# Three inputs of the state scan as TensorE products with diagonals of B, and the output stage in another order

## What was changed

Way G is replaced by a way p: GpSimd scales the identity by B, which gives a diagonal matrix for each of the tile's four blocks of 128 positions, and TensorE multiplies the turned dt*u by it, in place of the transpose. Three states (6, 8, 15) take this way instead of two (5, 9) of way G; ScalarE has 11 states instead of 12. |dt| is one ScalarE instruction of 1024 columns instead of two of 512. In the output stage the copy of the result out of PSUM moves from ScalarE to VectorE, one tile later, and VectorE's order within a tile changes.

```diff
--- before.py
+++ after.py
@@ -1060,6 +1060,7 @@
     NS, R, DIRS, T = 16, 8, 4, 512
     NT = L // T
     CH = T // P
@@ -1069,12 +1070,12 @@
     LAG = 6
     ROW_DT, ROW_B, ROW_C, ROWS = 0, 32, 64, 80
 
-    WAYS = "SVSSSGSSSGVSSSSS"
+    WAYS = "SVSSSSpSpSVSSSSp"
     by_scalar = [n for n in range(NS) if WAYS[n] == "S"]
-    by_pool = [n for n in range(NS) if WAYS[n] == "G"]
+    by_pool = [n for n in range(NS) if WAYS[n] == "p"]
     by_vector = [n for n in range(NS) if WAYS[n] == "V"]
     turned_ways = [n for n in range(NS) if WAYS[n] != "V"]
-    PER_S, PER_G, PER_V, PER_T = len(by_scalar), len(by_pool), len(by_vector), len(turned_ways)
+    PER_S, PER_P, PER_V, PER_T = len(by_scalar), len(by_pool), len(by_vector), len(turned_ways)
 
     def sb(name, shape, dt=F32):
         return es.enter_context(nc.sbuf_tensor("sc_" + name, shape, dt))
@@ -1091,7 +1092,7 @@
     xd = sb("xd", [ROWS, 2, T])
     BT = sb("BT", [P, 2, CH, NS])
     duT = sb("duT", [P, 2, CH, 2 * P])
-    bT_s, bT_g = sb("bT_s", [P, 2, CH, 2 * P]), sb("bT_g", [P, CH, 2 * P])
+    bT_s, diag = sb("bT_s", [P, 2, CH, 2 * P]), sb("diag", [P, 2, CH, P])
     dA = sb("dA", [P, ND, 2, T])
     h = sb("h", [P, NS, 2, T])
     Cb = sb("Cb", [P, NC, QS, T])
@@ -1123,7 +1124,7 @@
     dt_made, du_made = sem("dt_made"), sem("du_made")
     B_turned, BT_copied = sem("B_turned"), sem("BT_copied")
     du_turned, duT_copied = sem("du_turned"), sem("duT_copied")
-    bT_s_made, bT_g_made = sem("bT_s_made"), sem("bT_g_made")
+    bT_s_made, diag_made = sem("bT_s_made"), sem("diag_made")
     bT_turned = [sem(f"bT_turned{half}") for half in range(2)]
     B_spread, dBu_made = sem("B_spread"), sem("dBu_made")
     dA_made, hC_made, y_summed = sem("dA_made"), sem("hC_made"), sem("y_summed")
@@ -1260,19 +1261,20 @@
                                     Cb[:, piece % NC, n % QS, :].unsqueeze(1).to_broadcast([P, 2, T]), ALU.mult)\
               .then_inc(hC_made, 1)
 
-        def make_bT(tile, n):
-            wait(pool, duT_copied, tile.upto(2, 2))
+        def make_diag(tile, n):
+            at = by_pool.index(n)
             wait(pool, BT_copied, tile.upto(1, 1))
-            wait(pool, bT_turned[1], turned_before(tile, by_pool, n, 1))
-            nc.gpsimd.tensor_tensor(bT_g[:, :, :], duT[:, tile.j, :, :],
-                                    BT[:, tile.j, :, n:n + 1].to_broadcast([P, CH, 2 * P]), ALU.mult).then_inc(bT_g_made, 1)
+            wait(pool, bT_turned[1], turned_before(tile, by_pool, n, 2))
+            nc.gpsimd.tensor_tensor(diag[:, (tile.j * PER_P + at) % 2, :, :],
+                                    ident[:, :].unsqueeze(1).to_broadcast([P, CH, P]),
+                                    BT[:, tile.j, :, n:n + 1].to_broadcast([P, CH, P]), ALU.mult).then_inc(diag_made, 1)
 
         def body(tile):
             for n in range(NS):
                 weigh_by_C(tile, n)
                 there = ahead(tile, n + 4)
                 if there and there[1] in by_pool:
-                    make_bT(*there)
+                    make_diag(*there)
                 if tile.after() and n == 8:
                     make_du(tile.after())
 
@@ -1303,14 +1305,14 @@
             nc.scalar.activation(xd[:, tile.j, :], f_ps[0:ROWS, 0, :], ACT.Identity, bias=one_row[:, :])\
               .then_inc(xd_copied, 1)
 
-        def absolute(tile, half):
-            wait(act, dtraw_made, tile.upto(2, half + 1))
-            wait(act, dt_made, tile.upto(2, half - 1))
-            nc.scalar.activation(spl[:, half, :], f_ps[:, half, :], ACT.Abs).then_inc(absed, 1)
+        def absolute(tile):
+            wait(act, dtraw_made, tile.upto(2, 2))
+            wait(act, dt_made, tile.upto(2, 0))
+            nc.scalar.activation(spl[:, :, :], f_ps[:, :, :], ACT.Abs).then_inc(absed, 1)
 
         def softplus(tile, stage):
             if stage == 0:
-                wait(act, absed, tile.upto(2, 2))
+                wait(act, absed, tile.upto(1, 1))
                 nc.scalar.activation(spl[:, :, :], spl[:, :, :], ACT.Exp, scale=-1.0).then_inc(softplus_step, 1)
             else:
                 wait(act, softplus_step, tile.upto(2, 1))
@@ -1319,7 +1321,7 @@
         def copy_duT(tile, part):
             wait(act, du_turned, tile.upto(2, part + 1))
             wait(act, bT_s_made, tile.upto(PER_S, -PER_S))
-            wait(act, bT_g_made, tile.upto(PER_G, -PER_G))
+            wait(act, bT_turned[1], tile.upto(PER_T, -PER_T))
             nc.scalar.activation(duT[:, tile.j, part * 2:part * 2 + 2, :].rearrange("p c d -> p (c d)"),
                                  f_ps[:, part, :], ACT.Copy).then_inc(duT_copied, 1)
 
@@ -1343,7 +1345,7 @@
                                            scale=BT[:, tile.j, c, n:n + 1])
             ins.then_inc(bT_s_made, 1)
 
-        front = {2: (copy_xd,), 4: (lambda t: absolute(t, 0), lambda t: absolute(t, 1)),
+        front = {2: (copy_xd,), 4: (absolute,),
                  6: (lambda t: softplus(t, 0), lambda t: softplus(t, 1)),
                  12: (lambda t: copy_duT(t, 0),), 13: (lambda t: copy_duT(t, 1),)}
 
@@ -1382,7 +1384,7 @@
         def copy_BT(tile):
             wait(dve, B_turned, tile.upto(1, 1))
             wait(dve, bT_s_made, tile.upto(PER_S, -PER_S))
-            wait(dve, bT_g_made, tile.upto(PER_G, -PER_G))
+            wait(dve, diag_made, tile.upto(PER_P, -PER_P))
             nc.vector.tensor_copy(BT[:, tile.j, :, :],
                                   f_ps[:, 0, 0:CH * ROWS].rearrange("p (c r) -> p c r", r=ROWS)[:, :, ROW_B:ROW_B + NS])\
               .then_inc(BT_copied, 1)
@@ -1482,18 +1484,24 @@
             ins.then_inc(du_turned, 1)
 
         def turn_bT(tile, n):
+            wait(pe, duT_copied, tile.upto(2, 2))
             if WAYS[n] == "S":
                 at = by_scalar.index(n)
                 here = bT_s[:, (tile.j * PER_S + at) % 2, :, :]
                 wait(pe, bT_s_made, tile.upto(PER_S, at + 1))
             else:
-                here = bT_g[:, :, :]
-                wait(pe, bT_g_made, tile.upto(PER_G, by_pool.index(n) + 1))
+                at = by_pool.index(n)
+                wait(pe, diag_made, tile.upto(PER_P, at + 1))
             for half in range(2):
                 wait(pe, scanned[half], tile.upto(NS, n - 1))
+                channels = slice(half * P, (half + 1) * P)
                 for c in range(CH):
-                    ins = nc.tensor.transpose(b_ps[:, n % 2, half, c * P:(c + 1) * P],
-                                              here[:, c, half * P:(half + 1) * P], ident[:, :])
+                    to = b_ps[:, n % 2, half, c * P:(c + 1) * P]
+                    if WAYS[n] == "S":
+                        ins = nc.tensor.transpose(to, here[:, c, channels], ident[:, :])
+                    else:
+                        ins = nc.tensor.matmul(to, duT[:, tile.j, c, channels],
+                                               diag[:, (tile.j * PER_P + at) % 2, c, :], start=True, stop=True)
                 ins.then_inc(bT_turned[half], 1)
 
         def spread_B(tile, n):
@@ -1681,20 +1689,30 @@
             wait(dve, out_made, t.upto(1, 1 - J))
             nc.vector.tensor_tensor(vs[:, t.j, :, :], v[:, t.j, :, :], sz[:, t.j, :, :], ALU.mult).then_inc(vs_made, 1)
 
+        def copy_out(t):
+            wait(dve, out_made, t.upto(1, 1))
+            wait(dve, stored[t.j], t.loads() - 16)
+            nc.vector.tensor_copy(res[:, t.j, :, :], o_ps[:, t.j, :, :]).then_inc(res_made, 1)
+
         def body(t):
             norm_x(t)
+            if back(t, 1):
+                make_shift(back(t, 1))
             measure(t)
             wait(dve, measured, t.upto(1, 1))
+            if back(t, 3):
+                copy_out(back(t, 3))
+            average(t)
             if back(t, 2):
                 gate(back(t, 2))
-            average(t)
-            if back(t, 1):
-                make_shift(back(t, 1))
 
         for_tiles(dve, tiles, J, body, alone=2)
-        make_shift(Tile(tiles // J - 1, J - 1, J))
-        for j in (J - 2, J - 1):
-            gate(Tile(tiles // J - 1, j, J))
+        last = Tile(tiles // J - 1, J - 1, J)
+        make_shift(last)
+        copy_out(last.moved(-2))
+        for t in (last.moved(-1), last):
+            gate(t)
+            copy_out(t)
 
     @block.tensor
     def _(pe):
@@ -1767,11 +1785,6 @@
                                            scale=ln_w[:, half:half + 1], bias=ln_b[:, half:half + 1])
             ins.then_inc(v_made, 1)
 
-        def copy_out(t):
-            wait(act, out_made, t.upto(1, 1))
-            wait(act, stored[t.j], t.loads() - 16)
-            nc.scalar.activation(res[:, t.j, :, :], o_ps[:, t.j, :, :], ACT.Copy).then_inc(res_made, 1)
-
         def store(t):
             wait(act, res_made, t.upto(1, 1))
             act.dma_start(out.rearrange("y x c -> x y c")[columns(t), rows(t), :], res[:, t.j, :, :])\
@@ -1785,8 +1798,6 @@
                 normalize(back(t, 1))
             if back(t, 3):
```

(3 more changed lines are left out.)

## What the kernel has to compute

```python
# 4 directions, 256 channels, L = 65536 positions, 16 states n
delta = softplus(dts + bias)                      # dt
def step(h, inp):
    ut, dt, bt, ct = inp
    dA = exp(dt[..., None] * A4)
    h = dA * h + (dt * ut)[..., None] * bt[:, :, None, :]
    y = einsum('bkdn,bkn->bkd', h, ct)
# y = sum of the four directions, each put back in place, + u * D
y = (y - mu) * rsqrt(var + eps) * ln_w + ln_b
y = y * silu(z)
out = x + y @ W_out.T
```

## The kernel as it stood

| what | value |
| --- | --- |
| median of the runs | 27048.79 us |
| profiled execution, its own time | 27066.17 us |
| its span | 27064.5 us |
| granted TensorE clock, mean | 0.961 of full speed |
| busy, share of the span: TensorE / VectorE / ScalarE / GpSimd | 86% / 93% / 94% / 86% |
| scans, L1409 (VectorE) | 16256 in 19380.1 us, mean 1258 ns |
| weighing by C, L1259 (GpSimd) | 8192 in 19169.4 us, mean 2379 ns |
| decays, L1331 (ScalarE) | 16384 in 10667.5 us, mean 714 ns |
| scalings by B, L1342 (ScalarE) | 24576 in 10436.3 us, mean 500 ns |
| scalings by B, L1267 (GpSimd) | 1024 in 1958.3 us, mean 1912 ns |

### One profiled run, no edit

One profiled execution on the slowest core, in us unless ns is written; L12 is line 12 of the kernel. 1 busy time (PEld: TensorE's weight loads), 2 busy tenths in 40 slices (PEclk: granted clock), 3 DMA queues, 4 the chain that ended last, 5 costly groups with the idle time before them and its releaser, 6 DMA issues. The chain is left out here.

```text
span 27064.5 us, 569704 instructions
## 1 busy us (share of the span) xinstructions
PE 23280.6 (86%) x165188; PEld 18346.9 (68%) x165188; DVE 25056.8 (93%) x29020; ACT 25502.2 (94%) x51455; POOL 23169.8 (86%) x10977
## 2 busy tenths in 40 slices
PE   7998988888888888888888888888888888888887
PEld 4555457777777777777777776666666676767665
DVE  5776989999999999999999999999999999999985
ACT  6887579999999999999999999999999999999987
POOL 2111059999999999999999999999999999999984
PEclk8999999999999999999999999999999999999999
DMA  5111533333333333333333333333333333333347
GB/s 172 45 45 48 173 135 120 119 120 120 119 120 120 119 120 120 119 120 120 119 121 120 131 133 134 133 134 132 134 132 134 132 135 132 134 132 134 134 160 225
DMA packets 1633937, 3414.48 MB, mean 126 GB/s; under 512 B 262496, under 2 KB 854880, under 8 KB 1625576
## 3 DMA queue, kind: packets, MB, share of 16 engines
q1 hardware_dynamic: 1542632, 3210.00, 35.9%
q0 software_dynamic: 23552, 168.85, 1.5%
q10 hardware_dynamic: 67584, 33.56, 0.4%
HBM read 2890.26 MB, written 521.67 MB: 126 GB/s over the span
## 5 line engine op out<-in xcount | busy, mean ns | idle before, releaser
L1409 DVE TENSOR_TENSOR_SCAN sc_h<-sc_dA,sc_h,sc_b_ps 128x512 f32<-128x512 f32 x16256 | 19380.1, 1258 | 145.4 <-ACT sc_dA L1331 85.3
L1259 POOL TENSOR_TENSOR sc_hC<-sc_h,sc_Cb 128x1024 f32<-128x1024 f32 x8192 | 19169.4, 2379 | 260.1 <-DVE sc_h L1409 253.6
L1331 ACT ACTIVATE sc_dA<-sc_dt,sc_A 128x512 f32<-128x512 f32 x16384 | 10667.5, 714 | 0.0
L1342 ACT ACTIVATE sc_bT_s<-sc_duT,sc_BT 128x256 f32<-128x256 f32 x24576 | 10436.3, 500 | 231.3 <-PE sc_b_ps L1495 231.3
L1516 PE MATMUL sc_y_ps<-sc_ident,sc_hC 128*128 128x128 f32 x65536 | 8898.8, 283 | 1.7 <-POOL sc_hC L1259 1.2
L1495 PE MATMUL sc_b_ps<-sc_ident,sc_bT_s 128*128 128x128 f32 x49152 | 6761.1, 278 | 2339.7 <-ACT sc_bT_s L1342 1992.7
L1495 PEld LDWEIGHTS sc_b_ps<-sc_ident,sc_bT_s 128*128 128x128 f32 x49152 | 5386.4, 141 | 4261.3 <-issue 2659.4
L1516 PEld LDWEIGHTS sc_y_ps<-sc_ident,sc_hC 128*128 128x128 f32 x65536 | 7847.9, 147 | 2.3 <-POOL sc_hC L1259 1.8
L1267 POOL TENSOR_TENSOR sc_bT_g<-sc_duT,sc_BT 128x1024 f32<-128x1024 f32 x1024 | 1958.3, 1912 | 0.0
L1507 PE MATMUL sc_f_ps<-sc_xd,sc_by_rows 16*128 16x512 f32 x2048 | 1197.9, 665 | 822.2 <-DVE sc_dt L1379 821.4
L1495 PEld LDWEIGHTS sc_b_ps<-sc_ident,sc_bT_g 128*128 128x128 f32 x8192 | 1025.0, 157 | 826.8 <-DVE sc_h L1409 521.4
(11 more groups left out here) (162 smaller groups left out, 19103.4 us busy)
## 6 DMA issues: line engine op xcount, KB each, us to landing
sc_Cb<-C_scratch SPq DMA_DIRECT2D x4096, 512.0 KB, 3.6
sc_u<-u_scratch SPq DMA_DIRECT2D x512, 512.0 KB, 4.4
y_scratch<-sc_yo SPq DMA_DIRECT2D x512, 512.0 KB, 3.3
sc_yp<-y_scratch SPq DMA_DIRECT2D x256, 512.0 KB, 4.2
u_scratch<-cv_us POOLq DMA_DIRECT2D x32, 2048.0 KB, 6.5
u_scratch<-cv_uc POOLq DMA_DIRECT2D x32, 2048.0 KB, 6.5
ou_ya<-y_scratch SPq DMA_DIRECT2D x128, 512.0 KB, 4.0
ou_yb<-y_scratch SPq DMA_DIRECT2D x128, 512.0 KB, 4.9
```

The costliest lines, as they stand in the source:

```text
L1259: nc.gpsimd.tensor_tensor(hC[:, n % NH, :, :], h[:, n, :, :], Cb[:, piece % NC, n % QS, :].unsqueeze(1).to_broadcast([P, 2, T]), ALU.mult)\
L1331: ins = nc.scalar.activation(dA[:, n % ND, half, :], dt[:, tile.j, half, :], ACT.Exp, scale=A[:, tile.k, half, n:n + 1])
L1342: ins = nc.scalar.activation(bT_s[:, (tile.j * PER_S + at) % 2, c, :], duT[:, tile.j, c, :], ACT.Copy, scale=BT[:, tile.j, c, n:n + 1])
L1409: nc.vector.tensor_tensor_scan(tile.along(h[:, n, half, :]), tile.along(dA[:, n % ND, half, :]), tile.along(b_ps[:, n % 2, half, :]), star ...
```

## Expected

VectorE's work plus a longer wait before the copy of y was to bound the scan stage. 27049 + 330 (scan stage, 0.65 us x 512 tiles) - 30 (output stage) = 27350 us; predicted 27340 us, range 26900 to 27540.

## On the chip

Change in run time: +0.21%.

The changed kernel takes 27113.59 us (median of 13 runs, 27105.85 to 27122.77) where the kernel before takes 27059.27 us (13 runs): the ratio is 1.0021, with a 95% interval of 1.0013 to 1.0029. It is slower by 54 us, where 290 us were forecast, and its time lies inside the stated range.

A forecast was written before the change was run, and what follows sets the result against it.

The forecast's parts named there:

- the stated range: Time of the whole changed kernel: 26900 to 27540 us, around a predicted 27340 us.
- what bounds, and the mechanism: Scan stage: TensorE fits on average, about 40 us, but works in order, so state 6 lengthens VectorE's wait for y.
- the base of the sum: Scan stage: one tile takes 43.5 us, read at 20000 to 22000 us and applied to all 512 tiles.
- +330 us for the scan stage: Scan stage: a tile grows to about 44.1 to 44.2 us, +0.65 us x 512 tiles.
- the relief of ScalarE as 0.3 us inside one wait: Wait before the copy of y: faster ScalarE inputs give back about 0.3 us of the 1.1 us growth.
- the longer state and the rest: TensorE at state 6: eight products about 2.15 us against 1.04 us for transposes; VectorE's tile 42.6 + 1.3 + 0.3 us.
- The rival: Scan stage: TensorE gets ahead and hides the longer state; tile 43.0 us, time about 26770 us; chance of faster 0.22.
- forecast -30 us: Output stage: VectorE copying and an early shift remove TensorE's 0.24 us wait for normalized y, over 128 tiles.
- the forecast's own sum of 27350: Whole kernel: 27049 + 330 for the scan stage - 30 for the output stage = 27350 us.

## Review

### Why the prediction was right in direction and wrong in size

**The main cause of the outcome.** The change puts longer work on TensorE, state 6 as sixteen product instructions instead of eight transposes, directly ahead of the sum of the last state, which VectorE needs before it copies y. VectorE's wait there grew from 0.63 to 1.15 us a tile (320 to 590 us over the 512 tiles). That is the loss. The rest of the change works the other way in the scan stage, and the two nearly cancel: +54 us of 27059. With the sum done ahead of state 6, and nothing else altered, the changed kernel took 26474.98 us, 639 less. With the third product moved from state 6 to state 12 it took 26765.83 us, 348 less. The same swap of sum and state 6 in the kernel before gave only 97 us: ScalarE and GpSimd were 99.8% and 100% busy there in the last two directions. So with the sum first in both, the change as a whole gains 485 us, and the place of state 6 hid it. Most of that gain must be the relief of ScalarE and GpSimd, which is the work that the change takes away; the shares of the two, and of |dt| as one instruction, were not measured one by one.

**Right: what bounds, and the mechanism.** The forecast said that TensorE's order at state 6, not its total work, would set the end through the wait for y. The trace shows it, and so do the two runs just named; the first of them changed only TensorE's order.

**Wrong: the base of the sum.** The forecast said +330 us for the scan stage; the starts of the y copies give +33. The step that failed first is its base. The forecast read one tile as 43.5 us, from a stretch in directions 2 and 3, and multiplied the loss by all 512 tiles. In directions 0 and 1 a tile took 44.11 us before, and there the change gained: 43.87. Against this base the forecast tile of 44.15 us would have cost 256 x 0.04 = 10 us in those directions instead of 256 x 0.65 = 166. That is about half of the miss of 300. Of the extra 0.6 us, 0.4 were waits of the scans for decays and inputs (44.0 us from 8000 to 12000 us, 7.7 from 18000 to 22000). The profile of the kernel before showed them (145.4 us idle before the scans), and the forecast left them out. They go with TensorE's clock. Here are two tiles of the kernel before from the first two directions, one behind the other, each from one copy of y to the next. After the length come the busy times of TensorE, its weight loads, VectorE, ScalarE and GpSimd, then the granted clock:

```profile
10001.60:10045.81 44.21, 38.40 (x280) 32.33 (x280) 42.77 (x39) 43.32 (x88) 43.16 (x20) 0.96 0.37 119
10045.81:10089.22 43.41, 37.19 (x280) 30.71 (x280) 42.55 (x39) 43.38 (x88) 43.08 (x20) 1.00 0.35 122
```

In the first, TensorE runs at the lower clock for a part of the tile and the scans wait 0.57 us; in the second neither happens. Over directions 0 and 1 the 216 tiles in which the clock fell take 44.25 us and the 39 in which it didn't take 43.32. In the changed kernel the two kinds take about the same (43.88 and 43.85), with the scans' waits nearly gone. These directions also have TensorE add u * D; but both tiles above have it, so it doesn't bring the waits by itself. No run kept the clock up with all else equal, so the clock as the cause of these waits is read from the order in time and not isolated.

**Wrong: the relief of ScalarE as 0.3 us inside one wait.** It was sized only by what it brings forward ahead of the copy of y. Leaving ScalarE's scaling of state 15 out of the kernel before gave -231 us, 0.45 us a tile: the scans' waits fell by 103 us and those for y by 75. Leaving out state 6 instead gave +83 us. The relief itself is alike: in the first two directions a tile whose clock didn't fall takes 42.95 us without the scaling of state 15, 42.93 without that of state 6, and 43.32 before. The versions part in the tiles whose clock fell: 43.55 us against 45.45.

**Mis-sized: the longer state and the rest.** A product state was put at 1.1 us more than eight transposes; from its start to the start of the sum behind it, it is 0.91 us (1.79 against 0.88). The wait before the copy of y was to grow by 0.8 us and grew by 0.53. It was forecast at about 1.3 us and is 1.15, and VectorE's work with its short waits was forecast at 42.9 us and is 43.88 - 1.15 = 42.73. Together 0.3 us a tile, about 150 us, the other half of the miss. The stated time, 27340 us, also stands 10 us below the forecast's own sum of 27350.

**The other way out.** The rival said that TensorE would get far enough ahead and the tile fall to 43.0 us. As the change was ordered this didn't happen; with the sum first the tile was 42.6.

**Output stage: forecast -30 us, measured +8.** A tile went from 6.69 to 6.75 us. TensorE's wait for the normalized y (0.24 us before) nearly went, and the loop through gate, product, turn and affine stayed, as forecast. But the new order puts VectorE's operations beside GpSimd's sum of the two y, and operations of both engines became longer on average: the addition of the constant to the variance from 171 to 1131 ns, the gate from 1261 to 1471, GpSimd's power of the variance from 1019 to 1716. Two stretches after the change:

```profile
26503.73 2.35 POOL L1646 TENSOR_TENSOR ou_y<-ou_ya,ou_yb 128x1024 f32<-128x1024 f32 x1 [1.71 <-issue]
26504.75 1.37 DVE L1678 TENSOR_SCALAR ou_var<-ou_mv 128x4 f32<-128x4 f32 x1
...
26511.97 2.34 POOL L1646 TENSOR_TENSOR ou_y<-ou_ya,ou_yb 128x1024 f32<-128x1024 f32 x1 [3.84 <-DMA ou_yb<-y_scratch]
26512.21 3.18 DVE L1690 TENSOR_TENSOR ou_vs<-ou_v,ou_sz 128x1024 f32<-128x1024 f32 x1 [1.12 <-ACT ou_v L1784]
```

The small addition ends when GpSimd's operation does (26506.12 and 26506.08). The gate takes 3.18 us, its longest of 128, where its median is 1.224: it ends 1.08 us after GpSimd's operation does, nearly as if it had begun then. The Trainium skill, page "SBUF — State Buffer", section "SBUF: two separate sides", states that VectorE and GpSimd share one pair of ports: of a VectorE operation with two inputs in SBUF and a GpSimd operation that reads SBUF, the one that starts first has the ports for its whole instruction, and the other waits. The rows of the gate agree, to 0.14 us. That the collision ate the forecast 30 us was not tried.

### What to carry to other kernels

When engines run in a fixed order, ask of every added piece of work which wait it stands directly ahead of, not only how full its engine is: here state 6 turned ahead of one sum instead of behind it cost 639 us, and a product at state 6 instead of state 12 cost 348. Read the tile of every part of a stage (here the first two directions against the last two) before multiplying by the number of tiles, and look whether the tiles of one part come in two lengths. A change that looks neutral can be a gain and a loss of equal size; undo the suspected loss alone before giving it up.

### What the runs showed of the hardware

- **Less TensorE work can make TensorE late.** With transposes in place of the products, the granted clock in directions 0 and 1 was 0.93 instead of 0.98, in one tile eight transposes took 1.97 us after a wait of 1.99 us, and a tile took on average 44.03 us instead of 43.87, although most of the wait for y had gone (19.6 instead of 100.8 us from 8000 to 12000 us). In another tile of that run eight transposes took 1.09 us after the same wait, so the wait alone doesn't decide it. The Trainium skill, page "TensorE: Matmul & The Clock Gate", section "Part 1: The HAM clock gate", states that TensorE's clock has two levels, 1.2 and 2.4 GHz, that the lower is the default, and that TensorE's activity lifts it to the upper; the halved speed here agrees with the two levels. That the clock causes the whole difference in those directions is read from the traces and was not isolated.
- **The clock can undo a relief.** Two versions of the kernel before with the same amount of ScalarE's work left out, at state 6 or at state 15, differ by 27139.71 - 26828.95 = 311 us. In the first two directions their tiles take 42.93 and 42.95 us where the clock didn't fall, and 45.45 and 43.55 where it did. Why a fall costs more in the one than in the other stays open.
- **A small VectorE operation can be held until GpSimd's ends.** The addition of the constant to the variance, 128x4 elements, took 1131 ns on average after the change and 171 before, with the same shape; in the tile shown it took 1.37 us and ended 0.04 us after GpSimd's operation.
